# Attention, top-2 routing and eight experts on one core: score banks freed at attention's end, the weights' split moved under attention, 135 tiles for 136

## The diff under test

1. **Weights under attention.** W1 and W3 are eight pieces of 704 columns. Six are loaded in the lead-in by three DMAs on ScalarE's queue into the space of `probs`, which is free until b = 0; ScalarE rounds three of them at (-2, 2) and three at (-1, 1), GpSimd subtracts all six, and ScalarE waits for the six at b = 0. The last two are loaded at b = 16 into `late` and split by VectorE at (n - 2, 3). W2 is loaded at b = 16 to 18. GpSimd clears two key planes of `dense` instead of four; VectorE clears the others.
2. **Attention's end.** From the 12th last half on, `key_products` takes three pairs of banks in turn (two of `ps_s`, and `ps_st`) and waits for the exponential of three halves before. VectorE takes over three copies of `ps_o` (`drain_out`) and one of the values (`drain_values`). GpSimd's `heads` of sequence n - 2 moves ahead of three masks. Fillers (`drained_turns`: 4, 12 and 4) stand ahead of the last three steps of TensorE.
3. **Routing.** No loads and no split of weights; the token shares are computed ahead of the places; `expert_of` comes from 2 small comparisons, a sum and two matmuls instead of two passes over 1088 columns; `token` falls away; `named` is cleared by half; 14 fillers of 512 columns stand ahead of the first `ps_list`. `x1_rows` is laid out partition by partition, so a chunk's store writes 4160 bytes in a row per partition, and the 128 rows of a gather lie 33,280 bytes apart by partition.
4. **Experts.** n = 135.

```diff
@@ attention, SyncE
+                if b == LATE_AT:
+                    sp.dma_start(late[:], w3[:, (EARLY - PIECES // 2) * PIECE_WIDE:]).then_inc(late_landed, 16)
+                if W2_AT <= b < W2_AT + len(W2_PARTS):
...
@@ attention, GpSimd
-            for p in range(DENSE_RING):
+            for p in range(POOL_CLEARS):
...
+            for c in range(EARLY):
+                pool.wait_ge(piece_high, c + 1)
+                pool.tensor_tensor(kept["w_low"][:, piece_columns(c)], piece[:, piece_columns(c)],
+                                   kept["w_high"][:, piece_columns(c)].bitcast(F32), ALU.subtract).then_inc(
+                    piece_low, 1)
...
+                            if half == 0 and g == 2 and b == n - 1:
+                                make_heads(b - 1)
@@ attention, ScalarE
+            def take_piece(c):
+                act.wait_ge(piece_landed[c // TOGETHER], 16)
+                act.activation(kept["w_high"][:, piece_columns(c)], piece[:, piece_columns(c)], ACT.Copy).then_inc(
+                    piece_high, 1)
...
+                if b == 0:
+                    act.wait_ge(piece_low, EARLY)
...
+                    if b == FIRST + 1 and g == 1:
+                        wait_landed(act, dense_landed, 0, DENSE_LOADS)
+                        for i in range(EARLY // TOGETHER):
...
+                    if b == FIRST + 1 and g == 2:
+                        for c in range(EARLY // 2):
+                            take_piece(c)
+                    if b == FIRST + 2 and g == 1:
+                        for c in range(EARLY // 2, EARLY):
+                            take_piece(c)
@@ attention, VectorE
+            def late_piece(i):
+                dve.wait_ge(late_landed, 16)
...
+                    if g == 1 and has(b - 1) and drained(b - 1, 1):
+                        drain_out(b - 1, 1)
...
+                    if g == 2 and b + 1 == n - 1:
+                        drain_values(b + 1)
+                    if g == 3 and has(b) and drained(b, 0):
+                        drain_out(b, 0)
+                    if g == 3 and b == n - 2:
+                        for i in range(PIECES - EARLY):
+                            late_piece(i)
@@ attention, TensorE
+        def key_banks(b, g, half):
+
+            since = 2 * (GROUPS * b + g) + half - LAST_SCORED
+            if since >= 0 and since % KEY_BANKS < KEY_BANKS - 1:
+                at = CAUSAL_ORDER[since % KEY_BANKS][0]
+                return ps_s[:, at:at + 2, :]
+            return ps_st
...
+                if LAST_SCORED <= at < LAST_SCORED + GROUP // 2:
+                    pe.wait_ge(max_done, KEY_STEPS - GROUP // 2 + (at - LAST_SCORED) + 1)
+                elif at >= LAST_SCORED:
+                    pe.wait_ge(exp_done, at - KEY_BANKS + 1)
...
+            def drained_turns(name):
+                pe.wait_ge(exp_done, KEY_STEPS)
+                keep_busy(ps_st[:, 0, 0:L], TAIL_TURNS[name])
@@ routing
-            rows = x1_rows.rearrange("(c t p) d -> c p t d", p=P, t=STORE)
+            rows = x1_rows.rearrange("(p t) d -> p t d", p=P)
...
-            for i in range(2):
-                dve.wait_ge(high_done, i + 1)
-                part = slice(i * WIDE, (i + 1) * WIDE)
-                v.tensor_tensor(w_low[:, part], w_raw[:, part], w_high[:, part].bitcast(F32), ALU.subtract)
-                take(turns - 2 + i)
...
+            take(turns - 2)
+            take(turns - 1)
+            dve.wait_ge(experts_listed, 1)
+            v.tensor_scalar(expert_of[0:1, :], ps_total[0:1, 0:places], E - 1.0, None, ALU.min)
...
+            pe.wait_ge(counted_up_ready, 1)
+            for _ in range(KEEP_BUSY):
+                mm(ps_list[:, 0, :], behind_bf[:], counted_up[:].rearrange("p q o -> p (q o)")[:, 0:512],
+                   start=True, stop=True)
@@ experts_and_combine
-    n = pairs.shape[1]
+    n = TOPK * x1.shape[1] + EXPERTS - 1
```

More of the change, by code:

```diff
@@ L88, in attention @@
         probs = sb("probs", [P, GROUPS, GROUP, 2 * L])
+        piece = probs[:].rearrange("p g j t -> p (g j t)")
+        late = sb("late", [P, (PIECES - EARLY) * PIECE_WIDE])
         out_t = sb("out_t", [P, PAIRS, L])
@@ L349, in _ @@
                 v.tensor_copy(mask_bf[:, j, :], cst[:, P:2 * P]).then_inc(consts_ready, 1)
+            for p in range(POOL_CLEARS, DENSE_RING):
+                v.tensor_scalar(dense[:, p, :, 1, :], zeros[:].rearrange("p (g t) -> p g t", g=GROUPS), ones_rows, None,
+                                ALU.add).then_inc(q_cleared, 1)
             dve.wait_ge(first_loaded, 16 * FIRST_LOADS)
@@ L983, in _ @@
                    ones[0:1, 0:1], start=True, stop=True).then_inc(keys_turned, 1)
+            pe.wait_ge(passed_ready, 1)
+            for i, first in enumerate(sides_at):
+                wide = min(P, places - first)
+                last = mm(ps_total[0:1, first:first + wide], passed_sum[:, i:i + 1], consts_at("ident")[:, 0:wide],
+                          start=True, stop=True)
+            last.then_inc(experts_listed, 1)
             def spread_out(c):
```

173 lines of the change are left out of this document (109 added, 64 removed).

## What the kernel has to compute

```python
x = L0_attn_x                                   # (32, 256, 128), f32
q, k, v = split(x @ qkv_w.T + qkv_b)            # 16 heads of 8
att = softmax(causal(q @ k.T / sqrt(8)))        # per head, 256 x 256
x = layernorm(x + (att @ v) @ out_w.T + out_b)  # no gain, no bias
scores = softmax(x @ Wg.T)                      # 8 experts
w, idx = top_k(scores, 2); w = w / w.sum()
h = silu(x @ W1[e].T) * (x @ W3[e].T)           # hidden 352
y = sum over the two chosen e of w_e * (h @ W2[e].T)
out = layernorm(x + y)
```

## The kernel as it stood

| | |
|---|---|
| median of 3 runs | 970.11 us |
| lowest, highest | 959.4, 973.43 us |
| profiled execution, its own time | 967.69 us |
| span of its trace | 965.9 us |
| TensorE, VectorE, ScalarE, GpSimd busy | 83%, 60%, 50%, 57% of the span |
| mean granted TensorE clock | 0.912 |

### Its profile

How to read it: one execution, slowest core, us unless ns; L and a number is a source line. 1 busy time by engine, 2 the same in 40 slices (tenths; PEclk the granted TensorE clock), 3 DMA queues, 4 the chain that set the end, 5 groups by cost and what they waited for, 6 DMA issues and landing times.

```text
span 965.9 us, 22691 instructions
## 1 busy us (share of the span) xinstructions
PE 797.9 (83%) x7734; PEld 598.2 (62%) x7734; DVE 584.0 (60%) x1478; ACT 483.0 (50%) x1150; POOL 553.0 (57%) x719
## 2 busy tenths in 40 slices
PE   8899999999999999871458887878778778868876
PEld 6566666666666666541257876867677777757822
DVE  4778888888888888619924433344343344434446
ACT  1577777777777777747523222222222232222337
POOL 6356666666666666653056666656566566656652
PEclk8999999999999999975669899899899897999979
DMA  5344444444434443105911111111111111111196
GB/s 173 131 138 138 138 138 138 136 138 134 136 124 141 136 131 125 46 7 193 165 37 39 45 42 45 42 44 42 43 42 45 42 40 42 45 42 40 42 309 220
DMA packets 71597, 93.99 MB, mean 97 GB/s; under 512 B 10336, under 2 KB 50016, under 8 KB 71232
## 3 DMA queue, kind: packets, MB, share of 16 engines
q1 hardware_dynamic: 62640, 74.21, 25.0%
q0 software_dynamic: 8704, 17.98, 7.3%
q10 hardware_dynamic: 144, 0.35, 0.1%
HBM read 56.26 MB, written 34.14 MB: 94 GB/s over the span
## 4 chain that ended last, share of the span: by engine, by line
PE 21%; another core or an unknown queue 11%; issue 8%; DVE 5%; ACT 3%; DMA 1%; POOL 1%; ACTq 0%; DVEq 0%; SPq 0%; POOLq 0%
PE ps_xy L1264 6%; PE ps_a L1246 5%; PE ps_b L1246 4%; PE ps_h L1278 2%; PE ps_xy L1269 2%; DVE z_stats L1217 1%; ACT rows_out L1159 1%; DVE h L1201 1%; ACT act_a L1155 1%; ACT x_high L1163 1%; DVE offset L1223 1%; DVE x_low L1193 1%; DVE z_mv L1228 1%; POOL picked_rows L1136 1%
## 5 line engine op out<-in xcount | busy, mean ns | idle before, releaser
L378 DVE TENSOR_REDUCE neg_max<-ps_s 128x6 f32<-128x768 f32 x256 | 240.5, 950 | 33.4 <-PE ps_s L586 25.2
L242 POOL TENSOR_SCALAR_AFFINE_SELECT probs<-probs 128x512 f32<-128x512 f32 x256 | 162.9, 637 | 154.7 <-ACT probs L313 154.1
L313 ACT ACTIVATE probs<-ps_st 128x768 f32<-128x768 f32 x256 | 207.7, 811 | 65.7 <-PE ps_st L600 64.8
L1155 ACT ACTIVATE act_a<-ps_a 128x352 f32<-128x352 f32 x136 | 63.6, 467 | 305.0 <-DMA dense<-shift_t 142.8
L1136 POOL DMA_INDIRECT picked_rows<-rows_out,pairs x136 | 134.2, 986 | 127.9 <-ACT rows_out L1159 102.3
L1129 POOL DMA_INDIRECT xg<-x_rows,pairs x136 | 131.8, 969 | 79.8 <-issue 40.2
L1193 DVE TENSOR_TENSOR x_low<-ps_xy,x_high 128x128 fp32r<-128x128 f32 x136 | 39.1, 287 | 195.5 <-ACT x_high L1163 113.7
L1264 PE MATMUL ps_xy<-w_sb,h_t 128*128 (+1 forms) x816 | 128.4, 299 | 0.9 <-issue 0.9
L580 PE MATMUL ps_s<-dense 32*128 32x256 f32 (+1 forms) x1024 | 113.6, 297 | 13.6 <-ACT probs L313 9.9
L1264 PEld LDWEIGHTS ps_xy<-w_sb,h_t 128*128 128x128 f32 (+1 forms) x816 | 120.1, 212 | 6.1 <-issue 5.9
L580 PEld LDWEIGHTS ps_s<-dense 32*128 32x128 f32 x1024 | 77.6, 183 | 69.9 <-issue 59.7
(11 more groups left out here) (188 smaller groups left out, 1412.1 us busy)
## 6 DMA issues: line engine op xcount, KB each, us to landing
dense_rows<-split SPq DMA_DIRECT2D x32, 512.0 KB, 2.7
dense<-dense_rows SPq DMA_DIRECT2D x64, 256.0 KB
dense<-dense_rows SPq DMA_DIRECT2D x64, 128.0 KB
pick<-picked_rows SPq DMA_DIRECT2D x16, 512.0 KB, 5.4
x_rows<-y_all SPq DMA_DIRECT2D x8, 520.0 KB, 8.5
xt_sb<-xt SPq DMA_DIRECT2D x32, 128.0 KB, 2.3
x_sb<-x SPq DMA_DIRECT2D x32, 128.0 KB, 2.5
out<-normal SPq DMA_DIRECT2D x16, 256.0 KB
```

What stands on the lines that cost most here:

```text
L242: last = pool.affine_select(out=part, in_=part, compare_op=ALU.is_ge, fill=0.0, base=0, pattern=[[0, 2 * BLOCKS], [1, P]], channel_multipl ...
L313: act.activation(probs[:, g, 2 * half:2 * half + 2, 0:L + P], ps_st[:, :, 0:L + P], ACT.Exp, scale=float(HEAD_DIM) ** -0.5).then_inc(exp_d ...
L378: v.tensor_reduce(out=neg_max[:, h * GROUP + j:h * GROUP + j + 2, :], in_=ps_s[:, j:j + 2, 0:L + P].rearrange("p b (c t) -> p b c t", t=P) ...
```

## Timing with the edit

The edit saved 0.9% of the run time.

The changed kernel takes 957.2 us, median of 20 runs (949.7 to 967.1), the one before 964.7 us beside it (20 runs, 959.4 to 974.1). The ratio is 0.991, 95% interval 0.989 to 0.994: faster by 0.9%, within the 2% that the forecast set apart. The forecast was 954.0 us, range 946 to 963. Its profiled execution took 960.85 us, with a span of 959.0 us.

What follows compares the result with a forecast made beforehand. It took no single engine as full: attention's end a chain of waits, the expert stage a ring. From the profiled 967.69 us, + 1.0 - 6.5 - 5.0 - 3.2 gave 954.0 us, range 946 to 963.

Steps and rivals of the forecast that it cites:

- Lead-in: Before the first exponentials: added weight loads, roundings and subtractions cost +1.0 us; bounds 0 and +3.5.
- bad end: Lead-in: the first pair of weight pieces lands only at 24.2 us with all the rest, +3.5 us.
- Rival 1: Lead-in: weights hold up `dense` and the first exponentials, +3.5 instead of +1.0, shifts another 1 us; 957.5 us, chance 0.13.
- Attention's end: Last steps of attention: bank waits go and TensorE's clock stays up, -6.5 us; bounds -2.0 and -7.7.
- new waits: Attention's end: head transposes wait some 0.5 us for VectorE's copy, the projection of sequence n - 2 0.6 us for ScalarE's.
- Rival 2: Attention's end: the clock falls all the same, -2.0 for -6.5; 958.5 us, chance 0.11.
- Routing: Routing stage: VectorE's shorter work and a faster last store give -5.0 us; bounds -6.0 and -0.5.
- rival 3: Routing: the store keeps its pace, or fillers run over at the lower level, -0.5 for -5.0; 958.5 us, chance 0.08.
- One tile: Expert stage: one tile less saves one scatter period, -3.2 us; bounds 2.6 and 4.4 us.
- Middle: Middle of attention: later weight loads and VectorE's late split cost 0; bounds 0 and +1.

Runs made afterwards that it cites:

- hold: loads plus 28 fillers on TensorE ahead of the first score of sequence 1; ratio to the kernel before 0.989.
- loads: Changed kernel with its six early weight pieces spread in halves over later sequences, plus three unused loads in the lead-in; ratio to the kernel before 0.988.
- one pair: Changed kernel with one pair of score banks at attention's end, as before the change; ratio to the kernel before 0.997.
- the undoing: Changed kernel with its old number of tiles, 136; ratio to the kernel before 0.996, first to last scatter 414.4 us.

## Review

### Why the prediction came out as it did

The total was near, 954.0 against 957.2 us, but that is partly luck. The forecast took off 13.7 us; between the two profiles 6.9 came, between the two medians 7.5, about half. That miss of 6.2 us shrank to 3.2 in the total because the forecast started from a profiled execution, 967.69 us, that lies 3.0 us above the median of the kernel before in the result. The terms had errors of both signs.

**Lead-in: +1.0 forecast, +7.6 up to sequence 1, the term that failed.** Its bad end, +3.5, did not hold it either. The forecast let the six subtractions end 0.3 us behind the old first exponential; they ended at 32.24 us, near that, and were not what it waited for. Three steps were wrong. (1) The traffic: I set 0.79 MB of `dense` beside the 2.16 MB of weights. Windows of the kernel before show 136 GB/s from 16 to 26 us, so 1.36 MB, and after the change the engines are full for all ten. The first score of sequence 1 waited until 27.7 us, where I had 25 to 26. The Trainium skill has each DMA engine alternate between its queues by packet (DMA: Bandwidth & Descriptors, "Queues, rings and completion order"), which gave me 1 to 2 us. The trace agrees in kind: loads of `dense` issued by 20.7 us landed only at 27.7 us, behind the last weights at 26.2, with the engines at 0.96. It doesn't show the alternation itself. In *hold* the late score is worth 2.4 us. (2) I priced GpSimd's subtractions rightly (1.64 us measured, 1.62 forecast) and never asked what they do to VectorE. (3) I named no clock in the lead-in, though I did so at attention's end. By the profiles of *loads* and *hold* it is some 5.4 of the 8.1 us that the loads cost alone, the largest part. Rival 1 had a right mechanism, the weights holding up `dense`, but not VectorE's slow steps and not the clock; it gave 4.5 of the 7.6 us.

**Attention's end: -6.5 forecast, -7.6 measured.** Right in its step, and at the good bound of -7.7. The waits for the bank are gone, the clock stayed at 1.00, and *one pair* brings 6.6 of it back. Of the new waits that the forecast allowed for, some 1.1 us, the trace shows 0.27 and 0.17 us; the one for `heads`, 0.39 us before, grew to 1.25. Rival 2 is real but rare: one of eleven profiles with free banks and fillers, at 3.0 us.

**Routing: -5.0, measured -6.2.** Just beyond the good bound of -6.0. VectorE ends at 475.98 us, 36.9 us after the end of attention; the last chunk takes 2.4 us, and lands some 0.8 us behind it; the forecast had them level. The split of the sum was off: the store at its old speed would have cost 2.8 us, not 4.5, so rival 3 was too dear.

**One tile: -3.2.** -1.0 from the expert block's start in the two profiles, 2.6 to 5.2 us by the undoing. The pitch, 3.18 us (388.18 over 122), is close to the 3.17 of the earlier trace rows, and over 122 steps the difference takes back 1.4 us; the last twelve scatters took 20.6 us for 20.1. So the size of this term is supported, not pinned down. Its good bound was misread: the longest distance of two scatters in the trace before the change is 5.68 us, not 4.4.

**Middle: 0, measured +0.5,** inside the bounds. But the place I called VectorE's free time at (n - 2, 3) is where GpSimd works: `heads` took 0.92 us there and two masks 2.16 us, against 0.64 each elsewhere (the mean of all 32 `heads` is 640 ns, of all 256 masks 641). That should lengthen the one wait left, 1.25 us, by 0.3; moving the two pieces was not tried.

### What to carry to other kernels

Work put "in the idle time" of one engine has to be checked against three things beside that engine's queue: the DMA bytes that the window already moves (from the windows of the trace, not from the one transfer that you look at), the instructions of the engine that shares its SBUF access, and whether TensorE will stand longer than before. A stand of TensorE near a tight chain can be worth more than its length: in the profiles here 2.4 us of late data became 8.1. Small halves spread over the steady state, each in a gap that the timeline shows, cost nothing that shows (from B to sequence 30 357.3 us with them, 357.3 without), where the same work in the lead-in cost 8 us in the profile. And a term read from one profile of each kernel has to be held against repeated runs: the ratio gave 3 of these 8 us.
